# Float32 ids for the one-hot compares, and an in-place weighted sum, in a DLRM tower kernel

## The diff under test

Before the 8 compares of a picked table, VectorE copies that table's 256 ids from int32 into one float32 buffer, and the compares read the buffer. The copy waits until the compares of the table before have ended (they read the same buffer), and the compares wait for the copy. The weighted sum of layer 2 has no buffer of its own any more: it is written over the first half of that layer's output.

```diff
+        pids_float = sb("pids_float", [128, STEP], fp32)
...
-        weighted = sb("weighted", [128, STEP], fp32)
+        weighted = hid2[:, 0, :]
...
+        ids_float = sem("ids_float")
...
-                        nc.vector.tensor_scalar(weighted[:, :], hid2[:, 0, :], w3_sb[:, 0:1], None,
+                        nc.vector.tensor_scalar(weighted, hid2[:, 0, :], w3_sb[:, 0:1], None,
                                                 ALU.mult).then_inc(weighted_first, 1)
                     else:
                         dve.wait_ge(weighted_first, s)
-                        nc.vector.scalar_tensor_tensor(weighted[:, :], hid2[:, 1, :], w3_sb[:, 1:2], weighted[:, :],
+                        nc.vector.scalar_tensor_tensor(weighted, hid2[:, 1, :], w3_sb[:, 1:2], weighted,
                                                        ALU.mult, ALU.add).then_inc(weighted_ready, 1)
+
+            def float_ids(s, n):
+                if not (first(s) and n == 0):
+                    dve.wait_ge(onehot_ready, s * NP + n)
+                nc.vector.tensor_copy(pids_float[0:PICK_PART, :],
+                                      pids[0:PICK_PART, n, :]).then_inc(ids_float, 1)
...
+                    float_ids(s, n)
+                    dve.wait_ge(ids_float, s * NP + n + 1)
                     for c in range(PICK_CHUNKS):
                         last = nc.vector.tensor_scalar(onehot[0:PICK_PART, (par * NP + n) % 2, c, :],
-                                                       pids[0:PICK_PART, n, :],
+                                                       pids_float[0:PICK_PART, :],
                                                        row_id[0:PICK_PART, c:c + 1], None, ALU.is_equal)
                     last.then_inc(onehot_ready, 1)
...
-                    last = nc.tensor.matmul(dst[0:1, :], ones[:, :], weighted[:, :], start=True, stop=True)
+                    last = nc.tensor.matmul(dst[0:1, :], ones[:, :], weighted, start=True, stop=True)
```

## The program it belongs to

```python
e = jnp.stack([tbl_0[ids[:, 0]], ..., tbl_26[ids[:, 26]]], axis=1)      # (2048, 27, 128)
interactions = jnp.einsum('bfd,bgd->bfg', e, e).reshape(B, F * F)
x = interactions[:, TRIL_IDX]                                          # the 351 pairs i > j
h = jnp.concatenate([bottom_mlp_out, x, bottom_mlp_out], axis=1)        # 607 columns
h = jnp.maximum(h @ W_top1 + b_top1, 0.0)                               # 512
h = jnp.maximum(h @ W_top2 + b_top2, 0.0)                               # 256
y = h @ W_top3                                                          # (2048, 1)
```

## Where the time went without the edit

| | before |
|---|---|
| median of 3 runs | 431.26 us (429.86 to 432.48) |
| span of the profiled execution | 428.9 us |
| TensorE matmul busy | 375.2 us (87%); 44.68 of the 46 us from 246 to 292 us |
| VectorE busy | 203.8 us (48%) |
| ScalarE busy | 242.7 us (57%) |
| GpSimd busy | 302.5 us (71%) |
| granted TensorE clock, mean | 0.972 of full speed |
| chain that ended last | GpSimd 66%, "issue" 23%, TensorE 5%, ScalarE 3% |
| VectorE idle ahead of the one-hots | 39.1 us, 33.4 of it until a pick of TensorE ended |

### One profiled run, no edit

How to read it: one execution, slowest core, us unless ns; L and a number is a source line. 1 busy time by engine, 2 the same in 40 slices (tenths; PEclk the granted TensorE clock), 3 DMA queues, 4 the chain that set the end, 5 groups by cost and what they waited for, 6 DMA issues and landing times.

```text
span 428.9 us, 7991 instructions
## 1 busy us (share of the span) xinstructions
PE 375.2 (87%) x2880; PEld 352.8 (82%) x2880; DVE 203.8 (48%) x619; ACT 242.7 (57%) x465; POOL 302.5 (71%) x329
## 2 busy tenths in 40 slices
PE   0516696998999999999999899999999899997897
PEld 0516696998989899998999899989999899986885
DVE  6266465194057901892069504890189206950030
ACT  1122456844856485846774486638583677446823
POOL 5787777777777777777777777777777777773220
PEclk9977798999999999999999999999999999998999
DMA  6645353264125421444125412542144412621320
GB/s 189 179 170 165 106 159 118 65 198 152 52 67 183 151 82 52 147 129 154 51 67 196 164 50 57 192 159 67 55 148 124 151 51 68 202 71 32 92 66 0
DMA packets 30634, 49.14 MB, mean 115 GB/s; under 512 B 19046, under 2 KB 21064, under 8 KB 29583
## 3 DMA queue, kind: packets, MB, share of 16 engines
q1 hardware_dynamic: 19311, 27.53, 18.3%
q0 software_dynamic: 10048, 20.07, 16.5%
q10 hardware_dynamic: 1248, 1.18, 0.9%
HBM read 38.26 MB, written 10.49 MB: 114 GB/s over the span
## 4 chain that ended last, share of the span: by engine, by line
POOL 66%; issue 23%; PE 5%; ACT 3%; DMA 1%; POOLq 1%; ACTq 0%; DVE 0%
POOL rows L313 66%; ACT products L488 2%; PE shared L681 2%; PE prods L650 1%; PE prods L732 1%; PE shared L650 1%; DMA rows<-in_tbl,gids 1%; DMA gids_all<-in_gather_ids 1%; POOL gids L324 0%; PE shared L704 0%; POOLq L322 0%; ACT hid L456 0%; PE turned L716 0%; DVE weighted L581 0%; ACT features L471 0%
## 5 line engine op out<-in xcount | busy, mean ns | idle before, releaser
L313 POOL DMA_INDIRECT rows<-in_tbl,gids x304 | 293.8, 966 | 92.3 <-issue 91.3
L596 DVE TENSOR_SCALAR onehot<-pids,row_id 125x256 fp32r<-125x256 int32 x512 | 159.8, 387 | 39.1 <-PE shared L640 33.4
L640 PE MATMUL shared<-onehot,halves 125*128 125x256 f32 x1024 | 146.2, 298 | 33.7 <-ACT features L453 15.8
L640 PEld LDWEIGHTS shared<-onehot,halves 125*128 125x128 f32 x1024 | 133.5, 201 | 41.5 <-issue 18.3
L488 ACT COPY products<-prods 32x216 f32<-32x216 f32 (+1 forms) x256 | 135.1, 528 | 36.6 <-PE prods L732 33.5
L732 PE MATMUL prods<-features 128*123 128x108 f32 x1024 | 124.7, 279 | 12.1 <-ACT products L488 5.7
L732 PEld LDWEIGHTS prods<-features 128*123 128x123 f32 x1024 | 118.0, 192 | 20.8 <-ACT products L488 9.4
L453 ACT COPY features<-shared 128x256 f32<-128x256 f32 x64 | 39.1, 612 | 74.9 <-PE shared L640 74.8
L577 DVE TENSOR_SCALAR weighted<-hid,w_sb 128x256 f32<-128x256 f32 x8 | 2.8, 354 | 127.6 <-ACT hid L458 127.6
L716 PE MATMUL turned<-ident,rows 128*128 128x128 f32 x304 | 47.7, 278 | 2.7 <-DMA rows<-in_tbl,gids 2.7
L650 PE MATMUL shared<-x_half,w_half 128*128 128x256 f32 (+1 forms) x336 | 46.3, 289 | 1.0 <-ACT hid L456 1.0
(11 more groups left out here) (25 smaller groups left out, 50.5 us busy)
## 6 DMA issues: line engine op xcount, KB each, us to landing
pids<-in_pick_ids SPq DMA_DIRECT2D x8, 1024.0 KB, 4.8
scratch<-products SPq DMA_DIRECT2D x7, 864.0 KB, 4.0
rows<-in_tbl,gids POOLq DMA_INDIRECT x304, 2.5
rows<-in_tbl SPq DMA_DIRECT2D x8, 500.0 KB
scratch<-products SPq DMA_DIRECT2D x7, 416.0 KB, 4.7
x<-scratch SPq DMA_DIRECT2D x84, 27.0 KB
x<-in_bottom_t SPq DMA_DIRECT2D x8, 128.0 KB
hid<-in_w_pairs SPq DMA_DIRECT2D x3, 234.0 KB
```

The lines of the kernel that those rows point to most:

```text
L313: pool.indirect_dma_start(rows[:, par, t, g * DIM:(g + 1) * DIM], None, tables[f][:, :], bass.IndirectOffsetOnAxis(ap=gids[par][:, t * NG ...
L596: last = nc.vector.tensor_scalar(onehot[0:PICK_PART, (par * NP + n) % 2, c, :], pids[0:PICK_PART, n, :], row_id[0:PICK_PART, c:c + 1], Non ...
L640: last = nc.tensor.matmul(dst, halves[0:PICK_PART, n, half, c * DIM:(c + 1) * DIM], onehot[0:PICK_PART, (par * NP + n) % 2, c, :], start=( ...
```

## Expected

GpSimd's gathers bound the kernel, with TensorE almost as full and paced by VectorE in the picks. Seven steps of 2.7 us make 18.9 us, less 2.44 us slack, 16 us, taken as 14 us: 445.0 us, range 436 to 451 us.

## Measured

The edit cost 3.1% of the run time.

The changed kernel takes 443.63 us (median of 4 runs, 442.94 to 444.69), the kernel before 430.56 us (median of 4 runs, 428.55 to 432.48). The ratio is 1.0308, with a 95% interval of 1.0271 to 1.0345: 13.1 us slower. The profiled executions span 441.4 and 428.9 us.

What follows compares the result with a forecast made beforehand.

Steps and rivals of the forecast that it cites:

- That VectorE sets TensorE's pace in the picks: In a step's picks, VectorE's six tables run without a gap for 15.17 us; TensorE's last pick still waits 0.32 us.
- That a float32 compare is no faster than an int32 one: VectorE's compares: float32 expected no faster, from 354 ns against 387 ns; faster by over 0.5% overall got chance 0.04.
- About 0.45 us a table: VectorE's added time per picked table: a 323 ns cast, two waits of 0.04 us each, some 0.05 us lost overlap.
- That the two waits have a price of their own: Around each table's copy, VectorE's two waits on its own results were taken to cost 0.04 us each.
- Six tables a step, 2.7 us: In each step's picks, two tables are made ahead of need; the other six delay TensorE by 6 x 0.45 us.
- A slack of 2.44 us: At TensorE's wait for the last gather: 2.44 us, subtracted from the 18.9 us delay over seven steps.
- The forecast of 445.0 us: Whole kernel: predicted time with the change, range 436 to 451 us, chance 0.89 of slower by over 0.5%.
- That the sum in place costs nothing: Layer 2's weighted sum, written in place, keeps its instructions and waits and should add no time.

## Review

### Why the time came out near the forecast, and which steps were off

The main cause of the 13.1 us is that each copy of a table's ids stands between two waits of VectorE on its own results. VectorE's latencies then lie end to end, and a table's one-hots take 2.96 us on the mean, not 2.50, while TensorE waits for them: about 2.5 us a step. With the same 64 copies made one table early, so that neither wait finds anything unfinished, the kernel took 428.79 us and a table 2.54 us; with both waits and all the copies but int32 compares it took 443.56 us, as the changed kernel's 443.63 us.

**That VectorE sets TensorE's pace in the picks: right.** TensorE's waits for one-hots went from 2.7 to 15.1 us and the chain that ended last moved from GpSimd (66%) to TensorE and VectorE (44% and 25%).

**That a float32 compare is no faster than an int32 one: right.** 381 against 387 ns in the two traces, and with the compares put back to int32 beside the copies the time did not change. The forecast read this from the one float32 instruction of the same kind that the trace had, at 354 ns.

**About 0.45 us a table: right in size, and partly by luck.** The forecast added up a copy of 0.32 us, two waits of 0.04 us each and 0.05 us of lost overlap. In the trace of the changed kernel these measure 0.29 us for the copy, 0.11 and 0.04 us for the waits and 0.08 us of overlap (0.34 less 0.26), 0.52 us together; the compares, held less, give back some 0.05 us (the mean compare fell from 387 to 381 ns, times 8). That is an estimate of 0.47 us, and 2.96 - 2.50 = 0.46 us was measured. The parts do not have these prices when they stand alone. On the mean of the usual steps a table takes 2.54 us with the copies made early, 2.52 us with nothing but the wait until the compares have ended, 2.62 us with the copy and the wait behind it, and 2.96 us with both waits. The kernel's time hides the small ones: TensorE can fall behind by some 4 us before it shows, 0.1 us for each of 42 tables, and where the copy had the wait behind it alone, 432.65 us, it was the gathers that set the end.

The reason is in the trace before the change: one compare in each gather period of 1.25 us takes 0.55 us where the others take 0.34, some 0.2 us twice a table, so that 8 x 0.26 + 2 x 0.2 = 2.5 us is two gather periods. A compare held by a gather ends 1.06 us after that gather's start, however late it began, so a small delay ahead of it is taken out of the hold: that is what became of the lone wait. With the early copies fewer compares are held (1.6 a table take over 0.40 us, where it was 2.0), since no instruction is held when a gather meets the copy instead. With both waits a table no longer fits into two gather periods: 0.11 + 0.29 + 0.04 + 7 x 0.26 + 0.34 = 2.6 us without any hold. No run took the gathers away, so that this beat swallows the small delays is read from the traces and not shown by a run of its own. The Trainium skill, in "SBUF — State Buffer", section "SBUF: two separate sides", says that GpSimd and some of VectorE's instructions share a pair of ports which the first to come holds against the other, and that GpSimd cannot write its DMA descriptors meanwhile. The traces agree in both directions: a compare of 0.34 us takes 0.55 us beside a gather, with int32 and float32 ids alike, and with one copy for a whole step, 1.40 us long, the gather beside it took 1.55 us, not 0.94. A gather does not hold compares for its whole length, though: in the kernel before, those that begin up to 0.4 us after its start take 0.34 to 0.36 us.

**That the two waits have a price of their own: right, where a copy lies between them.** The Trainium skill, in "VectorE: DVE Perf Modes", section "The DRAIN you can't avoid", reports eight copies that took as long with a semaphore after each as with one after the last, so that a semaphore cost nothing extra. Here compares without a wait begin 0.26 us apart though each takes 0.34, and with a wait the next instruction begins 0.03 to 0.11 us after the end; one such wait a table cost the kernel no time (430.63 us), two waits with a copy between them cost 13.1 us. For these two waits the measurement decides.

**Six tables a step, 2.7 us: nearly right.** The forecast had six of a step's eight tables delay TensorE in each of seven steps. The second to the sixth of these grew by 2.46 to 2.72 us; the first, with 1.2 us together with the opening, grew by less. In the kernel with int32 compares beside the copies it grew by 2.5 us, so the 1.2 us is no rule of the first step.

**A slack of 2.44 us: too small.** The forecast took one wait of TensorE for gathered rows as the whole of what it can fall behind before it sets the end, and called it the wait for the last gather. This term of the sum was mis-sized: three more gathers follow that one, and the rows of the last land at 392.59 us, 3.7 us after TensorE's wait of 2.46 us has ended. In between TensorE has work for some 2.4 us at full clock; in the profiled execution before the change that work ran at a granted clock of 0.57 (16 pair products in 3.49 us, not 1.87) and filled the time, so that the second wait does not show. With only the weighted sum written in place the clock stayed at 1.00 there, and the waits for gathered rows show in full: 2.53 and 1.31 us at the end, 4.2 us in all. The last step, which should have added 2.5 us, gave 1.55 us back, which is 4.05 us. The slow clock itself cost some 0.5 us: from the landing of the last rows to the next weighted sum it is 21.49 us in the execution before the change (392.59 to 414.08) and 20.96 us with only the sum in place (391.77 to 412.73).

**The forecast of 445.0 us lay 1.4 us above the measured time, in part by luck.** The plain sum was 18.9 - 2.44 = 16.5 us, and it was cut to 14 us for what might be hidden, with no term to stand for the cut. The profiled executions differ by 12.5 us: of the 4.0 us between, 1.5 us are the first step's, 0.9 us the smaller growth of the other six, and 1.6 us the slack.

**That the sum in place costs nothing: right.** Alone it took 429.81 us, ratio 0.9982 (0.9955 to 1.0009).

What is left open: whether the copies' being written in place, rather than into a buffer of their own, has a share. The two kernels that copy in place differ only in when the copy is issued and took 428.79 and 432.65 us, so being early matters by itself; a second buffer of float32 ids, without the wait ahead of the copy, was not tried. Nor was it shown why the early copy is not lengthened where a compare is, why the gathers take longer where the copy stands right ahead of its own compares, or why the first step's growth differs between executions.

### What to carry to other kernels

An instruction added to an engine's chain is priced by what it puts end to end, not by its busy time: a copy of 0.28 us cost 0.46 us a table between two waits and 0.04 us, hidden in the slack, when it was issued one table earlier. Before adding prices, look for a beat from another engine, here a hold of 0.2 us at each gather, that can swallow one delay and not the sum of them. And take an engine's slack up to the last transfer that it needs, not from the first wait in the chain: a slow clock can fill a later wait and hide it.

### What the runs showed of the hardware that was not expected

- Int32 and float32 compares of 125 x 256 elements take the same time (median 341 ns in the kernel before and with early float32 copies), and GpSimd's gathers hold both: 0.55 us in place of 0.34 for the compare that begins some 0.5 us after a gather does. A held compare ends 1.06 us after the gather's start (1.06 in the kernel with the lone wait too, where it began later and took 0.43 us).
- The hold works the other way for a long instruction: beside a copy of 125 x 2048 elements, 1.40 us, a gather took 1.55 us in place of 0.94, and one such copy a step put the last gather 4.05 us later.
- TensorE's granted clock fell to 0.57 in the 4 us behind a wait of 2.46 us before the change, but stayed at 1.00 behind waits of 2.53 us (the sum in place alone) and 2.69 us (the lone wait) at the same place. Where it fell, 16 pair products took 3.49 us in place of 1.87, but the time grew by only some 0.5 us, since TensorE would have waited for the last gathered rows.
